# A graph attention layer and an expert layer: attention groups cut at any 128 rows, six buffers, and two norms as one scaling

### What is the reference?

```python
# x (3125, 256), src and dst (50000,), edge_attr (50000, 18); H = 16 heads, D = 8, DH = 128
def gnn(x, s, t, edge_attr):            # x is layer-normed
    qkv = x @ Wqkv + bqkv
    q, k, v = qkv[:, :DH], qkv[:, DH:2 * DH], qkv[:, 2 * DH:]      # heads of 8, 8 and 16
    ke = k[t] + edge_attr @ Wk_rpe + bk_rpe
    qe = q[s] * SCALE + edge_attr @ Wq_rpe + bq_rpe
    compat = einsum('ehd,ehd->eh', qe, ke)
    attn = segment_softmax(compat, s)   # maximum, exp and sum over the edges of one node s
    return segment_sum(v[t] * attn, s)
def ffn(x):                             # x is layer-normed
    mu, var = mean(x), var(x)           # a second norm
    xn = (x - mu) * rsqrt(var + EPS) * gamma + beta
    w, e = softmax(top_2(xn @ Wr + br)) # 8 experts, 2 for each row
    return sum(w_e * (gelu(xn @ W1[e] + b1[e]) @ W2[e] + b2[e]))
x = x + gnn(layernorm(x), src, dst, edge_attr)
x = x + ffn(layernorm(x))
```

### What does the change do?

- Groups are any 128 rows in a row of the sorted list, 123 of them. A group's nodes are a window of 128 that begins at the node of its first row (`node0`, found by counting). The group's q rows are loaded from a new table in HBM.
- Maxima and sums of a group go by the group alone. The sums are stored in HBM at the window's nodes, the first node's apart; groups that share a node are put together afterwards (`mend`), and the sums are read back in five chunks.
- RING is 6. SyncE issues the loads of group g + 6 before the stores of group g - 2. Queries and keys go by turns to banks 3, 4 and 6, 7, the copied keys to two buffers, and TensorE's order within a step is another.
- W2 is loaded during attention, into SBUF of its own.
- The residual goes from GpSimd to VectorE; the two norms become one scaling, which ScalarE does.

```diff
-    RING = 4
+    RING = 6
 
     AHEAD = 4
-
-    NG = (EP * EC + (N + 1) * (G - 1) + NB * (GS - G)) // GS
+    BEHIND = 2
+
+
+    NODES = NB * P
+    MOST_ROWS = (E - E % G) // G + 1 + (N - 1) + -(-(EP * EC - E) // G) + (NODES - N - 1)
+    NG = -(-MOST_ROWS // P)
     NSLOT = NG * GS
-
-
-    F_T, F_S, F_B, F_EA = 0, 1, 2, 3
+    assert NG <= P
...
-            def load_records(g, k, i):
-
+
+            def load_group(g):
+                k, i = g % RING, g // RING
                 ge(sp, S["new_ready"], g - RING + 1)
-                ge(sp, S["oh_ready"], g - RING + 1)
+                ge(sp, S["place_ready"], g - RING + 1)
                 ge(sp, S["tr_ea"], g - RING + 1)
                 ge(sp, S[f"kv_ready{k}"], i * 16 * G)
-                for tile, source, a, b in ((rec[k][:, :, :].rearrange("p j r -> p (j r)"), rec_groups, 0, G * RW),
-                                           (before[k][:, :], rec_before, B_S, B_S + 1)):
-                    one = source[g][:, a:b] if isinstance(g, int) else source[bass.ds(g, 1)].rearrange("g p r -> (g p) r")[:, a:b]
-                    sp.dma_start(tile, one, allow_slow_non_contiguous=True).then_inc(S[f"rec_ready{k}"], 16)
-
-            groups(sp, load_records)
-
-
-            sp.wait_ge(S["acc_done"], NG)
+                sp.dma_start(rec[k][:, :, :].rearrange("p j r -> p (j r)"), rec_groups[g]).then_inc(S[f"rec_ready{k}"], 16)
+                sp.dma_start(before[k][:, :], rec_before[g][:, B_S:B_S + 1], allow_slow_non_contiguous=True)\
+                    .then_inc(S[f"rec_ready{k}"], 16)
+                ge(sp, S["qk_done"], g - RING + 1)
+                first = sp.value_load(node0_i[0:1, g:g + 1], min_val=0, max_val=NODES - 1)
+                sp.dma_start(qw[k][:, :, :], in_parts(q_dram[bass.ds(first, P), :])).then_inc(S[f"rec_ready{k}"], 16)
+
+            def store_sums(g):
+                first = sp.value_load(node0_i[0:1, g:g + 1], min_val=0, max_val=NODES - 1)
+                sp.wait_ge(S["u_copied"], g + 1)
+
+                ge(sp, S["u_stored"], 48 * g)
+                sp.dma_start(firsts_dram[g:g + 1, :], sums[g % 2][0:1, :]).then_inc(S["u_stored"], 16)
+                sp.dma_start(sums_dram[bass.ds(first + 1, EVEN), :], sums[g % 2][1:EVEN + 1, :]).then_inc(S["u_stored"], 16)
+                sp.dma_start(sums_dram[bass.ds(first + EVEN + 1, P - EVEN - 1), :], sums[g % 2][EVEN + 1:P, :])\
+                    .then_inc(S["u_stored"], 16)
+
+            for g in range(RING):
+                load_group(g)
+
+            for g in range(NG + BEHIND):
+                if g + RING < NG:
+                    load_group(g + RING)
+                if g >= BEHIND:
+                    store_sums(g - BEHIND)
+                if g % 8 == 7 and g < 8 * MH:
+                    m = g // 8
+                    sp.dma_start(W2s[:, m, :].rearrange("p (e d) -> p e d", d=DIM),
+                                 W2[:, m * P:(m + 1) * P, :].rearrange("e p d -> p e d")).then_inc(S["ex_w"], 16)
...
+            sp.wait_ge(S["u_stored"], 48 * NG)
+            sp.dma_start(parts2[:, 0, :], firsts_dram[:, :]).then_inc(S["parts_read"], 16)
...
+            sp.wait_ge(S["mend_done"], 16)
+            for c in range(NCH):
+                sp.dma_start(acc[:, c * CB * AW:(c + 1) * CB * AW].rearrange("p (b w) -> p b w", w=AW),
+                             sums_dram[c * CB * P:(c + 1) * CB * P, :].rearrange("(b p) w -> p b w", p=P)).then_inc(S[f"acc_in{c}"], 16)
...
+            pool.wait_ge(S["u_stored"], 48 * NG)
+            nc.gpsimd.indirect_dma_start(parts2[:, 1, :], None, sums_dram,
+                                         bass.IndirectOffsetOnAxis(node0_row[:, 0:1], 0)).then_inc(S["lasts_read"], 16)
+            pool.wait_ge(S["mend_summed"], 2)
+            nc.gpsimd.indirect_dma_start(sums_dram, bass.IndirectOffsetOnAxis(node0_row[:, 0:1], 0),
+                                         whole[:, :], None).then_inc(S["mend_done"], 16)
...
-            pool.wait_ge(S["den"], 2)
-            with pool.Fori(0, NCH) as c:
-                heads = acc[:, bass.ds(c * (CB * AW), CB * AW)].rearrange("p (q d) -> p q d", d=DVA)
-                xc = xs[:, bass.ds(c * CB, CB), :].rearrange("p q d -> p (q d)")
-                nc.gpsimd.tensor_tensor(att[:, :].rearrange("p (q d) -> p q d", d=DV), heads[:, :, 0:DV],
-                                        den[:, bass.ds(c * (CB * H), CB * H)].unsqueeze(2).to_broadcast([P, CB * H, DV]), ALU.mult)\
-                    .then_inc(S["residual"], 1)
-                pool.wait_ge(S["residual"], 2 * c + 1)
-                nc.gpsimd.tensor_tensor(xc, xc, att[:, :], ALU.add).then_inc(S["residual"], 1)
-                pool.wait_ge(S["residual"], 2 * c + 2)
...
+                V.tensor_tensor(rel[k][:, :], node0[:, bass.ds(g, 1)], rec[k][:, 0, F_S:F_S + 1], ALU.subtract)\
+                    .then_inc(S["place_ready"], 1)
+                ge(dve, S["tr_s"], g - RING + 1)
+                V.tensor_tensor(new[k][:, 0:1], rec[k][:, 0, F_S:F_S + 1], before[k][:, :], ALU.not_equal).then_inc(S["new_ready"], 1)
...
-                before_it = fw[(k - 1) % 2][:, P - 1:P]
-                V.tensor_tensor_scan(fw[k % 2][:, :], pen[k][:, 0:P], bank[5][0:H, 0:P],
-                                     LOW if first else before_it, ALU.add, ALU.max).then_inc(S["fw_ready"], 1)
-                if ahead:
-                    starts(g + 3, (k + 3) % RING, i + (k + 3) // RING)
-
-                V.tensor_scalar(goes_on[:, :], pen[k][:, 0:1], 0.0, None, ALU.is_equal)
+                V.tensor_tensor_scan(fw[:, :], pen[k][:, 0:P], bank[5][0:H, 128:128 + P], LOW, ALU.add, ALU.max).then_inc(S["fw_ready"], 1)
+
+            def backward(g, k):
                 dve.wait_ge(S["fw_ready"], g + 1)
-                ge(dve, S["smt_done"], g)
-                V.tensor_tensor_scan(segm[:, P - 1::-1], pen[k][:, P:0:-1], fw[k % 2][:, P - 1::-1],
+                ge(dve, S["smt_done"], g - 1)
+                ge(dve, S["m_saved"], g - 1)
+                V.tensor_tensor_scan(segm[k % 2][:, P - 1::-1], pen[k][:, P:0:-1], fw[:, P - 1::-1],
                                      LOW, ALU.add, ALU.max).then_inc(S["sm_ready"], 1)
-
-                if not first:
-                    dve.wait_ge(S["sm_ready"], g + 1)
-                    V.scalar_tensor_tensor(dbuf[:, 0:1], segm[:, 0:1], before_it, goes_on[:, :], ALU.subtract, ALU.mult)\
-                        .then_inc(S["dbuf_ready"], 1)
 
             def shifts(g, k):
                 dve.wait_ge(S["smt_done"], g + 1)
-                V.tensor_tensor(diff[k][:, :, :], cc[k % 2][:, :, :], bank[6][:, None, 0:H].to_broadcast([P, G, H]),
+                V.tensor_tensor(diff[k % 2][:, :, :], cc[k % 2][:, :, :], bank[5][:, None, 0:H].to_broadcast([P, G, H]),
                                 ALU.subtract).then_inc(S["diff_ready"], 1)
-                V.tensor_copy(dT[k][:, :], bank[6][:, H:2 * H]).then_inc(S["dT_ready"], 1)
...
-            def shrink(g, k):
-
-                here = dve.value_load(blk_i[0:1, bass.ds(g, 1)], min_val=0, max_val=NB - 1)
-                mine = acc[:, bass.ds(here * AW, AW)]
-                dve.wait_ge(S["fac_ready"], g + 1)
-                ge(dve, S["acc_done"], g)
-                V.tensor_tensor(mine.rearrange("p (h d) -> p h d", d=DVA), mine.rearrange("p (h d) -> p h d", d=DVA),
-                                fac[k][:, :, None].to_broadcast([P, H, DVA]), ALU.mult).then_inc(S["acc_scaled"], 1)
-                return mine
-
-            def accumulate(g, mine):
-                dve.wait_ge(S["acc_scaled"], g + 1)
-                dve.wait_ge(S["seg_done"], g + 1)
-                V.tensor_tensor(mine, mine, bank[7][:, 0:AW], ALU.add).then_inc(S["acc_done"], 1)
-
-            for n in range(AHEAD - 1):
+            for n in range(AHEAD):
...
                 inner = not isinstance(g, int)
-                maxima(g, k, i)
-                shifts(g, k)
+                forward(g, k)
+                if inner or g + AHEAD < NG:
+                    starts(g + AHEAD, (k + AHEAD) % RING, i + (k + AHEAD) // RING)
+                backward(g, k)
                 if inner or g + 1 < NG:
                     products(g + 1, (k + 1) % RING)
-                if inner or g:
-                    mine = shrink(g - 1, (k - 1) % RING)
+                shifts(g, k)
                 if inner or g + 1 < NG:
                     scores(g + 1, (k + 1) % RING)
                     row_maxima(g + 1, (k + 1) % RING)
-                if inner or g:
-                    accumulate(g - 1, mine)
                 weighted(g, k)
...
+            def mend(ins, count):
+                ins.then_inc(S["mended"], 1)
+                dve.wait_ge(S["mended"], count)
+
+            dve.wait_ge(S["m_saved"], NG)
+            mend(V.tensor_tensor(last[:, 1:NG], maxes[:, 0:NG - 1, 1], no_last[:, 1:NG], ALU.add), 1)
+            mend(V.tensor_tensor(most[:, :], maxes[:, :, 0], last[:, :], ALU.max), 2)
```

(161 more changed lines are left out.)

254 lines of the change are left out of this document (137 added, 117 removed).

### Where does the old version spend its time?

The page is one execution under the profiler, slowest core; times in us unless marked ns, Lnnn a source line. Parts: engine busy times, 40 slices in busy tenths (PEclk is TensorE's granted clock), DMA queues, the critical chain, the costliest instruction groups (busy, mean ns, idle before and its releaser), DMA issues.

```text
span 1960.0 us, 41151 instructions
## 1 busy us (share of the span) xinstructions
PE 1470.5 (75%) x9029; PEld 1120.1 (57%) x9030; DVE 1301.4 (66%) x4361; ACT 666.0 (34%) x2265; POOL 1102.9 (56%) x1111
## 2 busy tenths in 40 slices
PE   5877877777873788888888888888875343999991
PEld 4756656656662666666666666666654242656560
DVE  6566666656665788888888888888776773444444
ACT  4333232322322444444444444444332111222220
POOL 1077777777777666666666666676552554121210
PEclk9976666666665999999999999999998556999996
DMA  9911111111112666666666666666995322111116
GB/s 263 349 34 33 37 32 33 38 32 33 38 32 73 175 175 172 172 172 173 173 172 170 171 175 173 166 179 166 150 149 89 137 77 98 57 57 56 58 49 207
DMA packets 142323, 235.10 MB, mean 120 GB/s; under 512 B 53045, under 2 KB 99770, under 8 KB 141914
## 3 DMA queue, kind: packets, MB, share of 16 engines
q0 software_dynamic: 53776, 155.75, 30.8%
q1 hardware_dynamic: 88522, 79.06, 13.9%
HBM read 180.79 MB, written 53.92 MB: 120 GB/s over the span
## 4 chain that ended last, share of the span: by engine, by line
PE 32%; issue 20%; DVE 19%; POOL 12%; DMA 8%; ACT 5%; DVEq 3%; ACTq 0%; POOLq 0%; SPq 0%
POOL sorted_edges L539 11%; PE bank L1594 6%; PE bank L1610 5%; PE bank L1480 5%; PE bank L1477 5%; DVE cc L835 4%; PE bank L1474 4%; DMA kv<-kv_table,rec 3%; ACT ke L1251 3%; DMA sorted_edges<-recb,pos 3%; PE bank L1352 3%; DVEq L882 2%; DVE prod L829 2%; DVE same L739 2%; PE bank L1487 2%
## 5 line engine op out<-in xcount | busy, mean ns | idle before, releaser
L557 POOL DMA_INDIRECT kv<-kv_table,rec x564 | 564.6, 1001 | 301.1 <-issue 249.1
L539 POOL DMA_INDIRECT sorted_edges<-recb,pos x392 | 400.9, 1023 | 211.7 <-issue 116.0
L1510 PE MATMUL bank<-wv,ohw 128*128 128x272 f32 x1128 | 298.9, 408 | 1.5 <-DVE wv L876 1.5
L1510 PEld LDWEIGHTS bank<-wv,ohw 128*128 128x128 f32 x1128 | 204.2, 191 | 39.1 <-DVE wv L876 1.6
L1251 ACT ACTIVATE ke<-bank 128x256 f32<-128x256 f32 x282 | 92.9, 381 | 375.1 <-PE bank L1480 375.1
L1474 PE MATMUL bank<-Wrpe,eaT 116*128 116x256 bf16 x564 | 111.0, 279 | 116.7 <-issue 85.0
L600 POOL DMA_INDIRECT expert_results<-yt,dest x57 | 54.4, 955 | 224.2 <-DVE yt L1101 224.2
L876 DVE TENSOR_TENSOR wv<-kv,wv 128x1024 f32<-128x1024 f32 x141 | 172.9, 1226 | 0.0
L1477 PE MATMUL bank<-q_tab,ohT 128*128 x846 | 142.1, 276 | 0.0
L1480 PE MATMUL bank<-kv,identb 128*128 128x256 bf16 x846 | 141.4, 277 | 0.0
L1416 PEld LDWEIGHTS bank<-cnt,loBT 128*128 128x128 f32 x784 | 130.4, 260 | 9.2 <-issue 9.1
(11 more groups left out here) (243 smaller groups left out, 3174.3 us busy)
## 6 DMA issues: line engine op xcount, KB each, us to landing
sorted_edges<-padrec SPq DMA_DIRECT2D x47, 366.0 KB
rec<-sorted_edges SPq DMA_DIRECT2D x141, 122.0 KB
kv<-kv_table,rec POOLq DMA_INDIRECT x564
xt<-routed_rows SPq DMA_DIRECT2D x57, 129.0 KB, 2.1
acc<-expert_results SPq DMA_DIRECT2D x5, 1280.0 KB, 7.1
sorted_edges<-recb,pos POOLq DMA_INDIRECT x392, 2.2
W1s<-in_L_ffn_W SPq DMA_DIRECT2D x2, 2048.0 KB, 15.3
W2s<-in_L_ffn_W SPq DMA_DIRECT2D x4, 1024.0 KB, 9.5
```

The lines of the kernel that those rows point to most:

```text
L539: nc.gpsimd.indirect_dma_start(rec_dram, bass.IndirectOffsetOnAxis(pos[k][:, j:j + 1], 0), recb[k][:, j, :], None).then_inc(S[f"scat{k}"], 16)
L557: nc.gpsimd.indirect_dma_start(kv[k][:, j, :], None, kv_dram, bass.IndirectOffsetOnAxis(rec[k][:, j, F_T:F_T + 1].bitcast(I32), 0)).then_i ...
L1510: mm = T.matmul(bank[7][:, 0:AW], oh32[k][:, :], wv[k % 2][:, j, :, :].rearrange("p h d -> p (h d)"), start=(j == 0), stop=(j == G - 1))
```

### What were the times without the change?

| | before |
|---|---|
| median of 3 runs | 1963.36 us (1961.98 to 1964.62) |
| the profiled execution: its time, its span | 1961.78 us, 1960.0 us |
| PE, PEld busy | 1470.5, 1120.1 us |
| DVE, ACT, POOL busy | 1301.4, 666.0, 1102.9 us |
| TensorE clock granted, mean | 0.843 |
| HBM, over the span | 120 GB/s |

### What happened to the run time?

Run time went down by 8.4%.

The kernel after takes 1796.82 us (median of 4 runs, 1789.75 to 1806.05), the kernel before beside it 1962.68 us: a ratio of 0.9156, 95% interval 0.9111 to 0.9202, so 166 us less. The forecast was 1751 us in 1700 to 1820 us. The profiled execution took 1789.75 us and is the fastest of the four.

The account below looks back on a forecast made before the run. GpSimd's four gathers were to bound a group. Attention -196 us, norms -18 and -5, clearing records -3 made -222; with 10 given back, 1963 - 212 = 1751 us, 8 times in 10 between 1700 and 1820 us.

Parts of the forecast that it names:

- the two main mechanisms: Attention stage: groups fall from 141 to 123 and each from 6.06 to 5.35 us, together -196 us.
- The pace of a full group: Attention stage: GpSimd's four gathers of 1.00 us, each with about 0.30 before it, give 5.2 us; 5.35 taken.
- The remaining work of a group: Attention stage: 4.5 us on DVE and 4.8 on PE per group, just below GpSimd's 5.2 us.
- the second pair of banks: Attention stage: with a second key buffer it opens the PE, ACT, DVE loop that paced groups at 6.06 us.
- the passes taken from DVE: Attention stage: passes over the accumulators, about 0.43 us each, leave DVE.
- Groups counted at one price: Attention stage: all 123 groups at 5.35 us, 658 us, against 141 at 6.06, 854 us.
- the 10 us given back: Attention stage: start and drain of the deeper pipeline cost 10 us, turning -222 into -212 us.
- The norms: Behind attention: four chunks of norms save 18 us together and the first chunk's changes another 5 us.
- ten scatters of 1.27 us: Norms: they set a chunk at about 12.7 us instead of 17.1, -18 us over four chunks.
- The start: First norms chunk: loses GpSimd's residual and the 6.3 us scaling, waits for stores, mending and reload; -5 us together.
- The beginning: Before the first gather: clearing the records moves fewer bytes, -3 us.
- The risk that did not come: Attention stage: PE, busy over 90% of a group, granted 1.2 GHz; about 2270 us in all; slower given 0.04.

### Why the prediction came near, and which terms were off

**What was forecast.** 1751 us, 212 us less, in 1700 to 1820; it came to 1797 us, 166 us less, inside the range. Direction and the two main mechanisms held. Of the 212 us forecast, the 172 us between the profiled executions fall short by 17 in the attention stage, 14 in the norms and 9 before the first gather. All three misses point the same way, and one explanation was too simple.

**The main cause: fewer groups, and a shorter group whose pace GpSimd's four gathers set.** Of the 172 us between the two profiled executions, the groups beyond the first 108 gave 103 us (33 groups in 235 us became 15 in 132 us), and the first 108 groups gave 67 us (6.04 us each became 5.42). With the groups cut from 123 to 108 and nothing else changed, the kernel took 1675 us instead of 1797, and the attention stage was 102 us shorter, 6.8 us for each of the 15 groups left out: a group is worth about its full pace. So the number of groups is the larger part of the gain, the pace the other. The pace's share is less sure than the 67 us look, since the same full groups took 5.54 and 5.57 us in two other runs, which would make it 51 to 54.

**The pace of a full group: forecast 5.35 us, measured 5.42.** Right in size and in the bound. (The forecast's 0.30 us before each gather is what the trace has between gathers issued back to back; the row it was read from has 0.51 on average, waits included. The remaining work of a group, put at 4.5 us for DVE and 4.8 for TensorE, came to 3.7 and 4.7.) Before the change GpSimd was idle 67.8 us before 133 gathers; after it, 0.30 us before each. With DVE's weighted values cut into four passes the pace fell to 5.12 us, which is four times a gather of 0.98 us and 0.30 us before it, as 5.42 is four times 1.05 and 0.30: GpSimd's four gathers set the pace. The forecast took a gather at 1.00 us as it was before the change. It did not see that a gather that meets DVE's long pass lasts longer, and that now nearly every group has one.

**What opened the way to that pace: only partly shown.** The forecast gave the second pair of banks as the reason, and the passes taken from DVE beside it. With TensorE's old order and one pair of banks a full group took 5.68 us, with two passes of 128x272 put back on DVE 5.52 us, and with both 5.83 us, against 6.04 before the change. Unchanged full groups took 5.42 to 5.57 us, so the passes alone gave back nothing that can be seen, the closed loop 0.1 to 0.3 us, and both 0.3 to 0.4 of 0.62. GpSimd's waiting shows it without that scatter: beyond the 0.30 us before every gather it stood idle 0.79 us a group before the change, 0 after it, 0 with either put back, and 0.30 with both. So the loop was shortened in several places and the gathers took over as the bound. How the rest divides stays open. The old order met ACT's new copy of the sums and made another loop than the old one. A ring of four was not tried, nor was DVE's register load before the old scaling, 0.30 us in each group, which left together with the passes.

**Groups counted at one price: the term that missed most.** The forecast took 123 groups at 5.35 us, so the last 15 at 80 us; at the 7.1 us they took, they are 107. This input's rows fill 107.6 groups; the last 15 hold only unused slots, which all name row 0 of the k and v table, and were issued at 7.1 us each. With 1536 different rows named instead, they went at 5.7 us and the kernel took 1775 us, a ratio to the kernel before of 0.9029 (0.9007 to 0.9052) instead of 0.9156. The DMA engines spent 50 us on these gathers instead of 92 for the same 14.2 MB. The kernel before shows the same signs, in its groups from 120 on at 6.65 us on average instead of 6.05, with the DMA engines busy 0.96 of the time at 150 GB/s between 1390 and 1480 us; it was there to be read before the forecast. Against that, the 10 us given back for the start and drain of the deeper pipeline were hardly needed: from the last gather to the last sums it took 26.6 us before and 28.3 after.

**The norms: forecast -23 us, measured -9.** A chunk was forecast at 12.7 us, set by ten scatters of 1.27 us, and took 14 to 15 us. The scatters don't set it: a chunk is one chain from DVE (multiply, add, statistics) to ACT (scaling), PE (transposing, logits) and back to DVE (ranking), and all of it passes before the next. Only at the end do the scatters still left run back to back, for 24 us in both kernels. So behind the first scaled chunk the stage lost 12 us instead of 18. The start was forecast 5 us shorter and is 3 us longer: from the last sums to the first scaled chunk 33 us before and 36 after. Mending takes a gather of 5.8 us, a matmul of 2.2, a scatter of 5.3 and a reload of 5.5, each waiting for the one before it.

**The beginning: forecast -3 us, measured +6.** The forecast counted only that fewer records are cleared. That does count: with 15 groups fewer to clear and to place, the first gather came at 625.3 us instead of 631.1. But the change also adds work ahead of the sort, which the forecast put at nothing. SyncE issues 27 more stores of zeros, 26 for the sums and one for the q table, and DVE's first projected rows waited for the last of them, which landed at 102.6 us. Then DVE finds the first node of every group in four new passes of about 3.3 us. Two pieces of the chain of the kernel after:

```profile
97.02 5.63 DMA q_table<-zwide
...
110.34 3.28 DVE before_it L830
```

The 17th scatter of the sort began 12.2 us later than before the change (129.4 against 117.2 us), the last one still 4.5 us (624.3 against 619.8). From there the first gather is 1.5 us further away, as the first load of q rows takes 1.9 us. Why the sort made up the other 8 us isn't shown.

**The risk that did not come.** A fall of the clock to 1.2 GHz under a busier TensorE was priced at 2270 us. In the stretch from 1000 to 1200 us PE was busy 182 us of 200, and the granted clock was 0.99 of 2.4 GHz; over the first 108 groups it was 0.96, and 1.00 in the kernel before from 1000 to 1200 us.

### What carries over to other kernels?

Once a stage runs in step, its time is the number of its steps times the pace of its slowest engine. Price the steps that carry no real work by rows of their own, because padding that reads one and the same row can be the dearest. Where GpSimd issues indirect transfers and sets the pace, keep long DVE passes with two inputs in SBUF away from them or cut them into short ones, even at the price of more DVE time. A merge through memory at the end of a stage is a chain of full transfer latencies: count each of them.

### What did the runs show of the hardware?

- A gather issued by GpSimd while DVE was inside the pass of 128x1024 with two inputs in SBUF lasted 1.67 us on average (36 of the 139 gathers that started between 700 and 900 us); one that started at any other time lasted 0.95 us, also during the products, which have one input in PSUM. With passes of 0.42 us none lasted over 1.23 us. The Trainium skill, SBUF — State Buffer, section SBUF: two separate sides, says that DVE and GpSimd share a pair of ports as an exclusive lock for the whole instruction, and that a DVE operation with two SBUF inputs takes it against a GpSimd operation that reads SBUF. The gather takes its row numbers from SBUF, and by that rule these traces agree: one that started 0.10 us into the pass ended 0.82 us after it, nearly its usual 0.94.
- The phase of the two engines matters. In the kernel after a group took 5.1 to 5.2 us where the gathers met the passes near their end, and then lasted 1.11 us on average (groups 72 to 107), and 5.7 to 5.8 us where they met them early and lasted 1.67 us (groups 12 to 47). With the pass cut into four the pace was 5.10 to 5.18 us all along.
- 128 reads of one row of 1792 bytes by each gather kept the DMA engines busy 1.8 times as long as the same bytes from different rows (92 against 50 us).
